# Attention block on eight cores: interleaved row stacking, and another order for the second chunk's projections

**Trace summary.** How to read it: one execution, slowest core, us unless ns; L and a number is a source line. 1 busy time by engine, 2 the same in 40 slices (tenths; PEclk the granted TensorE clock), 3 DMA queues, 4 the chain that set the end, 5 groups by cost and what they waited for, 6 DMA issues and landing times.

```text
span 140.1 us, 2859 instructions; the slowest of 8 cores (137.8 to 140.1 us)
## 1 busy us (share of the span) xinstructions
PE 125.5 (90%) x1056; PEld 81.2 (58%) x1056; DVE 90.6 (65%) x248; ACT 68.2 (49%) x110; POOL 53.7 (38%) x90
## 2 busy tenths in 40 slices
PE   2839999930999999999899999999999999999795
PEld 1539658920556576544456555545565677558583
DVE  6254269740505878899998979788489522534683
ACT  4000243340035388645648586586745978950220
POOL 7651500898005533579943102200306841030400
PEclk9985699975579999999999999999999999999999
DMA  3999697594699998990000000000000000110002
GB/s 76 161 295 246 203 78 74 114 152 84 139 330 171 202 201 171 141 105 1 5 0 7 0 0 0 5 0 0 0 5 2 0 5 0 42 37 0 0 5 75
DMA packets 12259, 10.96 MB, mean 78 GB/s; under 512 B 1746, under 2 KB 11218, under 8 KB 12246
## 3 DMA queue, kind: packets, MB, share of 16 engines
q1 hardware_dynamic: 12006, 10.24, 35.7%
q0 software_dynamic: 240, 0.54, 4.9%
HBM read 4.99 MB, written 0.52 MB: 39 GB/s over the span
## 4 chain that ended last, share of the span: by engine, by line
PE 74%; DMA 9%; SPq 7%; DVE 5%; issue 2%; POOL 1%; POOLq 0%; ACT 0%
PE ps_o L1063 14%; PE ps_x L1014 13%; PE ps_t L1046 11%; SPq L402 6%; DMA wm<-wmod 5%; PE ps_t L982 5%; PE ps_x L1020 4%; PE ps_x L1125 4%; DMA ks<-parts 4%; DVE mpart L756 4%; PE ps_x L943 2%; PE ps_x L1029 2%; PE ps_t L1133 2%; PE ps_x L1088 1%; PE ps_t L1125 1%
## 5 line engine op out<-in xcount | busy, mean ns | idle before, releaser
L756 DVE TENSOR_REDUCE mpart<-ps_x 128x1 f32<-128x512 f32 (+1 forms) x75 | 48.2, 686 | 19.4 <-PE ps_x L1020 15.6
L633 ACT ACTIVATE probs<-ps_t 128x1024 f32<-128x1024 f32 (+3 forms) x48 | 37.7, 809 | 13.6 <-PE ps_t L1046 12.8
L1014 PE MATMUL ps_x<-ks,qs 107*128 107x512 bf16 (+1 forms) x89 | 27.2, 355 | 6.1 <-issue 5.7
L528 POOL TENSOR_SCALAR_AFFINE_SELECT probs<-probs 128x256 f32<-128x256 f32 x32 | 13.3, 416 | 40.3 <-ACT probs L633 40.1
L1063 PE MATMUL ps_o<-probs,v 128*17 128x256 f32 (+3 forms) x384 | 23.6, 330 | 0.0
L1046 PE MATMUL ps_t<-qs,ks 107*128 107x256 bf16 (+3 forms) x192 | 22.8, 246 | 0.0
L1046 PEld LDWEIGHTS ps_t<-qs,ks 107*128 107x128 bf16 x192 | 15.4, 98 | 8.0 <-issue 2.2
L1014 PEld LDWEIGHTS ps_x<-ks,qs 107*128 107x128 bf16 x89 | 8.0, 98 | 16.6 <-issue 9.1
L1020 PE MATMUL ps_x<-mask_b,ident_b 128*128 128x256 bf16 (+1 forms) x43 | 13.8, 320 | 0.0
L1063 PEld LDWEIGHTS ps_o<-probs,v 128*17 128x17 f32 x384 | 8.0, 96 | 9.1 <-issue 6.5
L611 ACT ACTIVATE parts<-ps_t,bqkv 128x512 bf16<-128x512 f32 (+1 forms) x5 | 3.2, 644 | 16.6 <-PE ps_t L982 16.4
(11 more groups left out here) (164 smaller groups left out, 191.3 us busy)
## 6 DMA issues: line engine op xcount, KB each, us to landing
ks<-parts SPq DMA_DIRECT2D x24, 128.0 KB, 5.9
qs<-parts SPq DMA_DIRECT2D x24, 64.0 KB, 3.9
xs<-x SPq DMA_DIRECT2D x4, 256.0 KB, 7.2
wm<-wmod SPq DMA_DIRECT2D x1, 768.0 KB, 9.6
wm<-wmod SPq DMA_DIRECT2D x1, 512.0 KB, 7.1
wse<-wse_t SPq DMA_DIRECT2D x1, 512.0 KB, 7.2
x<-xo SPq DMA_DIRECT2D x1, 512.0 KB, 9.2
out<-res SPq DMA_DIRECT2D x4, 128.0 KB, 1.7
```

The source lines that it names most:

```text
L528: pool.affine_select(out=pr, in_=pr, compare_op=ALU.is_ge, fill=0.0, base=1, pattern=[[0, HG], [2, OT]], channel_multiplier=-1).then_inc(m ...
L633: act.activation(probs[u % NP_BUF][:, :, 0:width], ps_t[u % 2][:, :, 0:width], ACT.Exp, scale=SCORE_SCALE).then_inc(exp_done, 1)
L756: dve.tensor_reduce(mpart[:, t % 2, h0:h0 + heads, i - CI * c, piece], bank_of(("score", c, t, k))[:, 0:heads * keys].rearrange("p (h n) - ...
L1014: mm = pe.matmul(bank[:, h * keys:(h + 1) * keys], qs[:, c, HG * t + h0 + h, q0:q0 + P], ks[:, HG * t + h0 + h, key0:key0 + keys], start=( ...
```

**Old kernel.**

| what | value |
|---|---|
| time, 2 runs | 142.24 and 156.62 us, median 149.43 |
| the profiled execution's own time | 141.81 us |
| its span, slowest core | 140.1 us (others 137.8 to 139.7) |
| busy: PE, VectorE, ScalarE, GpSimd | 125.5, 90.6, 68.2, 53.7 us |
| 35 to 52 us: PE busy, granted clock | 17.00 of 17 us, 0.84 |
| 52 to 70 us: PE, VectorE, GpSimd busy | 17.49, 16.83, 13.11 of 18 us |
| ScalarE L638, copy of the maxima rows | 7 times, 1016 ns each |
| stores: DMA issue to landing, median | keys 128 KB 5.9 us, queries 64 KB 3.9 us |

**Task.**

```python
mod = (silu(c) @ wmod).reshape(4, 6, 1, 256)          # sa, ca, ga, sb, cb, gb
ga, gb = sign(ga) * max(|ga|, 0.25), sign(gb) * max(|gb|, 0.25)
h = layernorm(x) * (1 + ca) + sa                      # x: 4 x 1024 x 256
x = x + ga * (causal_attention(h; 16 heads of 16, scores / 16) @ Wo.T + bo)
h = layernorm(x) * (1 + cb) + sb
w = softmax(h @ W_gate); w = sum of the two largest, each over their sum
x = x + gb * (h @ W_shared.T + w * (h @ W_expert.T) + bias)
```

**Change tried.** The row of `ks` and `qs` that holds copy r of feature d moves from 16 r + d to 6 d + r. The products summed are the same. The order list changes between the first scores and attention unit 6: the second chunk's four projections are placed one by one between pairs of scores and behind unit 0, the second value projection behind that, "gbc" behind unit 1 and "bvo" behind unit 2. The second head group's scores start after those of the first are done.

```diff
-    norm 0 1, late, store 0 2 0, qk 0 3, store 0 3 0, store 0 2 1, part 0 3 1, store 0 2 2, gbc, v 0 0,
-    v 0 1, modc 1, h 1 0, h 1 1, part 0 3 2, store 0 3 1, score 0 0 0, score 0 1 0, score 0 0 1, qk 1 0, v 1 0,
-    store 0 3 2, store 1 0 0, store 1 0 1, qk 1 1, score 0 0 2, score 0 0 3, score 0 1 1,
-    score 0 0 4, store 1 0 2, store 1 1 0, score 0 0 5, score 0 1 2, split 0 0 0, store 1 1 1, part 1 0 1, qk 1 3,
-    part 1 0 2, part 1 1 1, bvo, qk 1 2, store 1 1 2, m 0 0, split 0 0 1, store 1 3 0, split 0 0 2, part 1 1 2,
-    split 0 0 3, split 0 0 4, part 1 2 1, score 0 1 3, score 0 1 4, score 0 1 5, v 1 1, split 0 1 0,
-    split 0 1 1,
-attend 0, split 0 1 2, split 0 1 3, split 0 1 4, score 0 2 0, score 0 2 1, store 1 2 0, store 1 2 1,
-attend 1, store 1 2 2, score 0 2 2, score 0 2 3,
-attend 2, score 0 2 4, part 1 2 2,
-attend 3, score 0 2 5, split 0 2 0, store 1 3 1, split 0 2 1, weigh 0, m 0 1, weigh 1, score 0 3 0, score 0 3 1,
-    split 0 2 2, split 0 2 3, part 1 3 1,
-attend 4, score 0 3 2, score 0 3 3, score 1 0 0, part 1 3 2, weigh 2, weigh 3,
+    norm 0 1, late, store 0 2 0, qk 0 3, store 0 3 0, store 0 2 1, part 0 3 1, store 0 2 2, v 0 0,
+    v 0 1, modc 1, h 1 0, h 1 1, part 0 3 2, store 0 3 1, store 0 3 2, score 0 0 0, score 0 0 1, qk 1 0, part 1 0 1,
+    store 1 0 0, part 1 0 2, store 1 0 1, store 1 0 2, score 0 0 2, score 0 0 3, qk 1 1, part 1 1 1, store 1 1 0,
+    part 1 1 2, store 1 1 1, store 1 1 2, score 0 0 4, score 0 0 5, split 0 0 0, v 1 0, split 0 0 1, split 0 0 2,
+    split 0 0 3, split 0 0 4, score 0 1 0, score 0 1 1, qk 1 2, part 1 2 1, store 1 2 0, part 1 2 2, store 1 2 1,
+    store 1 2 2, m 0 0, score 0 1 2, score 0 1 3,
+attend 0, qk 1 3, part 1 3 1, store 1 3 0, score 0 1 4, score 0 1 5, part 1 3 2, store 1 3 1, store 1 3 2,
+    split 0 1 0, split 0 1 1, split 0 1 2, split 0 1 3, split 0 1 4, score 0 2 0, v 1 1,
+attend 1, score 0 2 1, gbc, score 0 2 2, score 0 2 3,
+attend 2, score 0 2 4, bvo,
+attend 3, score 0 2 5, split 0 2 0, split 0 2 1, weigh 0, m 0 1, weigh 1, score 0 3 0, score 0 3 1,
+    split 0 2 2, split 0 2 3,
+attend 4, score 0 3 2, score 0 3 3, score 1 0 0, weigh 2, weigh 3,
...
                 for r, x in enumerate(K_PARTS if which == "k" else Q_PARTS):
                     if x == part:
-                        rows_to = slice(DH * r, DH * (r + 1))
+                        rows_to = slice(r, ROWS, len(Q_PARTS))
```

More of the change, by code:

```diff
@@ L125 @@
+attend 4, score 0 3 2, score 0 3 3, score 1 0 0, weigh 2, weigh 3,
 attend 5,
-attend 6, split 0 2 4, score 1 0 1, score 1 0 2, weigh 4, store 1 3 2, score 0 3 4, scale 0, scale 1, weigh 5,
+attend 6, split 0 2 4, score 1 0 1, score 1 0 2, weigh 4, score 0 3 4, scale 0, scale 1, weigh 5,
     score 1 0 3, score 0 3 5,
```

**Estimate beforehand.** TensorE was taken to bound the kernel from the first score on. 142.2 + 1.7 + 1.5 + 1.5 - 0.8 - 0.6 = 145.5 us, less some overlap of the waits, gave 144.8 us, range 139.5 to 148.5.

**After the run.** Slower: a run takes 7.1% more time than it did.

The change makes the kernel slower: 152.72 us (median of 11 runs) against 142.43 us (median of 10), ratio 1.071 with a 95% interval of 1.065 to 1.077. In the profiled execution the slowest core's span goes from 140.1 to 149.4 us; the other cores' go from 137.8 to 139.7 us to 144.6 to 149.1 us.

The account below looks back on a forecast made before the run.

Parts of the forecast that it names:

- work moved behind TensorE's idle gap ahead of the first score is paid in full: Gate spread moved from the idle gap before the first score to behind attention unit 1, where TensorE bounds: +1.7 us.
- A new wait of about 1.5 us ahead of attention unit 0: Ahead of unit 0, TensorE waits for ScalarE's first part, stage and 1.02 us maxima copy: about 1.5 us.
- 1 to 2 us of wait for the mask behind GpSimd's gates: Before weigh 2, GpSimd's five gate operations between the masks of units 1 and 2 delay TensorE: +1 to 2 us.
- less some overlap: Closing step of the sum: the terms give 145.5 us, and overlap of the waits lowers that to 144.8 us.
- 0.5 to 1 us back from the stacked rows: Stores ahead of the first score end earlier with rows spread over 96 partitions: 0.5 to 1 us back.
- 0.6 us from VectorE fed more evenly: Near 65 to 70 us, VectorE fed more evenly saves TensorE's short waits: about 0.6 us.
- The strongest way to the other side: Spread key-store writes land about 4 us earlier, clock returns sooner, masks' wait hidden: near 139 us; over 2% faster, chance 0.22.

**Why the prediction missed its range, though it had the direction.**

It forecast 144.8 us with a range up to 148.5 us; the kernel took 152.72 us. **The main cause of the slowdown is that the new order list makes TensorE wait twice in a stretch that it bounds, 2.99 us for a copy on ScalarE and 2.60 us for a mask on GpSimd, and that on the slowest cores the clock falls behind both; 1.7 us of matmuls moved into that stretch come on top.** With the list changed at just the two places that make the waits (which also takes these matmuls out again), the kernel took 142.94 us in the one run that can be compared, against 142.4 us before the change.

The account for the slowest core, from its first score to the transposes of the first finished group: 33.29 us before (68.24 - 34.95), 44.70 us after (77.36 - 32.66), 11.4 us more. The waits are 5.6 us of it and the matmuls that spread the gates 1.7 us. Core 4, whose clock stayed full behind both waits, shows these nearly alone (with 0.37 us of a third wait, behind unit 0): 33.10 us before, 40.61 us after, 7.5 us more. Core 0 took 4.1 us more than core 4 (44.70 against 40.61): 2.2 us between unit 0 and the third weighing (18.57 against 16.38 us) and 1.3 us from there to the transposes (10.42 against 9.12 us), both with a lower clock on core 0, and 0.6 us ahead of unit 0 (15.71 against 15.11 us), where core 0's clock came back later after the first score (0.75 against 1.00 granted from 36 to 38 us). Against the 11.4 us stands core 0's first score, 2.3 us earlier, which leaves 9.1 us.

- **That work moved behind TensorE's idle gap ahead of the first score is paid in full, +1.7 us for the matmuls that spread the gates: right, as far as shown.** With these matmuls early and only GpSimd's gate operations late, a core with full clock took 14.95 us from unit 0 to the third weighing instead of 16.38 us, 1.4 us less, and waited as long for the mask. With the whole gate spread put back ahead of the second chunk the kernel took 146.93 us, 5.8 us less: the matmuls, the wait for the mask and the clock behind it together.
- **A new wait of about 1.5 us ahead of attention unit 0: mis-sized, 2.99 us.** The term counted ScalarE's first part of the projected tile, its stage and the copy of the maxima rows. It overlooked that the list also puts the tile's second part ahead of the copy, and that this part waits 1.26 us for GpSimd and runs 0.63 us, 1.9 us together. With the copy ahead of that part the wait was 1.09 us, so the term as counted was worth no more than that, and the kernel took 148.79 us.
- **1 to 2 us of wait for the mask behind GpSimd's gates: mechanism right, size 2.60 us.** The 7.8 us of operations were read rightly. With only GpSimd's operations late the wait stayed at 2.6 us, and with them early too it was gone on all cores.
- **The failed step: the sum of the waits, "less some overlap", with no term for the clock.** The prediction took 0.7 us off for an overlap; the two waits stand one after the other and both are there in full. And the price of a fall of the clock behind each of them was missing (the clock stood only among the reasons for a faster kernel), though the profile before showed it: TensorE idles up to 34.95 us, and the granted clock is then 0.50 until 40.3 us. After the change core 0 was granted 0.50 of full speed, 1.2 GHz, from 48 to 54 us. By an estimate from the measured sizes, 142.4 + 1.7 + 2.99 + 2.60 - 1.25 us for the stacked rows = 148.5 us, so wait sizes alone would have left the time at the edge of the range; the two falls of the clock on core 0, 2.2 and 1.3 us, are most of the 4.2 us above that. With the first wait filled by matmuls, unit 0 started at the same time and the clock stayed full behind it on all eight cores. This fits what the Trainium skill says in "TensorE: Matmul & The Clock Gate", Part 1: the throttled state is the default and activity releases it. By that rule filling a wait should help, and the trace agrees for the first wait; but the kernel took 151.54 us, only 1.2 us less and hardly clear of noise, as all eight cores now lost their clock behind the second wait, where only three had before.
- **0.5 to 1 us back from the stacked rows: a little low.** Alone they made the kernel 1.25 us faster (141.06 against 142.31 us). That this came through an earlier first score, as the prediction has it, is not shown: the first score came only 0.5 us earlier at the median of the cores. But the median landing fell from 5.9 to 4.4 us for a key store and from 3.9 to 2.2 us for a query store. The Trainium skill, "SBUF — State Buffer", section "Door 1: The DMA port swizzle", ties a transfer's rate to the number of the 16 ports that its partitions reach; by its table partitions 0 to 15 lie in four ports, and the 16 partitions 0, 6, ... 90 in thirteen. The shorter landings agree with it; no run here shows the ports.
- **0.6 us from VectorE fed more evenly, which would have spared TensorE short waits around the first finished group: not seen.** Core 4, which kept its clock, has three such waits there, of 0.16, 0.19 and 0.16 us; the kernel before has 0.15, 0.20 and 0.16 us.
- **The strongest way to the other side, the long stall among the key stores going away, for a time near 139 us: it did not.** The six issues still took 8.30 us against 9.87 us on the slowest core, and at the median of the eight cores 8.3 against 8.5 us.

**What to carry to other kernels.**

When one program order serves several engines, an item moved on the bounding engine moves on all of them. Walk each engine's own list around the new place and ask what now stands ahead of the short operation that the bounding engine waits for: here a 0.63 us operation with a 1.26 us wait of its own, and 7.8 us of gate work ahead of a 0.4 us mask. Here TensorE's two waits added up in full. And where an idle stretch of the same kernel is already followed by a lower granted clock, a new wait may cost clock too: here 1.2 to 2.2 us behind waits of 2.6 to 3 us on some cores, and the slowest core sets the time. Behind a wait of 1.1 us no core paid it.

**What the runs showed of the hardware that was not expected.**

Waits of the same length cost some cores their clock and others not. With the whole change, in one execution, the 2.99 us ahead of unit 0 were followed by a lower clock on cores 0, 2, 3, 6 and 7 and by full speed on cores 1, 4 and 5; the 2.60 us ahead of the third weighing by a lower clock on cores 0, 1 and 7. The price of one fall behind the first wait came in steps: from unit 0 to the third weighing the cores took 16.4 us without it and 17.6 or 18.6 us with it, that is 1.2 or 2.2 us. The two cores that fell both times, 0 and 7, had the longest spans, 149.4 and 149.1 us; the two that never fell, 4 and 5, the shortest, 144.6 and 145.6 us. With the gate spread alone put back, a lower clock followed the same wait of 2.99 us on five cores again, but partly on others: 0, 1, 3, 5 and 7. A wait of 1.1 us ahead of unit 0 was followed by full clock on all eight cores, in both kernels that had it. And a core that keeps its clock at the first wait may lose it at the next: with the first wait cut to 1.1 us seven cores lost it behind the second wait, with the first wait filled by matmuls all eight, against three with the whole change. What decides it is not shown. With the filling all eight cores took 42.5 to 43.4 us from the first score to the transposes, against 40.5 to 44.7 us with both waits open.
